# Local attention: the length of a query moves from the query to the exponential

### What does this kernel compute?

```python
q, k, v = split(shift_token(x) @ wqkv)            # 8 heads of 64 channels
q = q / clip(norm(q), 1e-12) * q_scale
k = k / clip(norm(k), 1e-12) * k_scale
q, k = rotary_xpos(q, k)                          # t * cos * s + rotate_half(t) * sin * s
sim = einsum('bhwid,bhwjd->bhwij', q * 8, k)      # windows of 64, looking one window back
attn = softmax(where(mask, -max, sim))
x = x + (attn @ v) @ wo
```

### What does the change do?

Raw q is rotated: VectorE takes the cosine product of q straight from PSUM, and ScalarE copies raw q to SBUF for GpSimd's sine products. The inverse lengths of q are kept for four tiles, GpSimd negates them, and the exponential takes them as its scale; its bias is the row minimum times the inverse length, a small product on VectorE. All four exponentials of a pair now wait for that product, and VectorE moves the scores ahead of inverting the sums of the pair before. The output projection waits for ScalarE's copy and VectorE's cosine product of q instead of the norms.

```diff
-                SS, RN = tb("w_ss", [P, 2, 2 * FH]), tb("w_rn", [P, 2, 2 * FH])
+                SS, RN, NRN = tb("w_ss", [P, 2, 2 * FH]), tb("w_rn", [P, 4, 2 * FH]), tb("w_nrn", [P, 4, FH])
...
                         def sines(T, m, n):
                             past(e, S["rT_psum"], 2 * (T - 1))
-                            e.wait_ge(S["qk_ready"], 2 * T + n + 1)
+                            e.wait_ge(S["k_ready"] if n else S["q_ready"], T + 1)
...
+                        def negate(T, m):
+                            wait_alone(e, S["rn_ready"], T + 1)
+                            e.tensor_scalar(NRN[:, m, :], RN[:, m, 0:FH], -1.0, 1.0, ALU.mult, ALU.mult).then_inc(S["nrn_ready"], 1)
...
                             prep(2, lambda T, m: sines(T, m, 0))
+                            prep(2, negate)
                             prep(2, lambda T, m: sines(T, m, 1))
...
+                        def raw_queries(T, m):
+                            past(e, S["rs_ready"], 4 * T - 2)
+                            e.activation(QK[:, 0:INNER], ps[:, QBANK, :], ACT.Copy).then_inc(S["q_ready"], 1)
...
                             past(e, S["pT_psum"], 2 * (2 * T + s - 3))
+                            e.wait_ge(S["bias_ready"], 2 * T + s + 1)
                             for j in range(4):
-                                e.wait_ge(S["s_moved"], 4 * (2 * T + s) + j + 1)
-                                e.activation(PR[:, t, s, j, to:to + n], SBS[:, s, j, 0:n], ACT.Exp, scale=-1.0,
-                                             bias=MN[:, m, s, j:j + 1], accum_out=SM[:, m, s, j:j + 1]).then_inc(S["p_ready"], 1)
+                                e.activation(PR[:, t, s, j, to:to + n], SBS[:, s, j, 0:n], ACT.Exp, scale=NRN[:, m, 4 * s + j:4 * s + j + 1],
+                                             bias=BI[:, m, s, j:j + 1], accum_out=SM[:, m, s, j:j + 1]).then_inc(S["p_ready"], 1)
...
                             prep(1, squares)
+                            prep(1, raw_queries)
                             pair(2, evac)
...
                             past(e, S["rs_ready"], 4 * T)
-                            for n in range(2):
-                                e.tensor_tensor(QK[:, n * INNER:(n + 1) * INNER].rearrange("p (h c) -> p h c", c=FD),
-                                                ps[:, QBANK + n, :].rearrange("p (h c) -> p h c", c=FD),
-                                                RN[:, m % 2, n * FH:(n + 1) * FH].unsqueeze(2).to_broadcast([P, FH, FD]), ALU.mult)\
-                                 .then_inc(S["qk_ready"], 1)
+                            e.tensor_tensor(QK[:, INNER:2 * INNER].rearrange("p (h c) -> p h c", c=FD),
+                                            ps[:, QBANK + 1, :].rearrange("p (h c) -> p h c", c=FD),
+                                            RN[:, m, FH:2 * FH].unsqueeze(2).to_broadcast([P, FH, FD]), ALU.mult).then_inc(S["k_ready"], 1)
 
                         def cosines(T, m, n):
-                            e.wait_ge(S["qk_ready"], 2 * T + n + 1)
+                            if n:
+                                e.wait_ge(S["k_ready"], T + 1)
+                            src = QK[:, INNER:2 * INNER] if n else ps[:, QBANK, :]
                             e.tensor_tensor(RC[:, n * INNER:(n + 1) * INNER].rearrange("p (h c) -> p h c", c=FD),
-                                            QK[:, n * INNER:(n + 1) * INNER].rearrange("p (h c) -> p h c", c=FD),
+                                            src.rearrange("p (h c) -> p h c", c=FD),
...
+                        def bias(T, m, s):
+                            e.wait_ge(S["s_moved"], 4 * (2 * T + s) + 4)
+                            e.tensor_tensor(BI[:, m, s, :], MN[:, m, s, :], RN[:, m, 4 * s:4 * s + 4], ALU.mult).then_inc(S["bias_ready"], 1)
...
                             prep(2, lengths)
+                            pair(0, move)
                             pair(1, invert)
-                            pair(0, move)
+                            pair(0, bias)
                             prep(2, norm)
...
                             e.wait_ge(S["yg_ready"], T + 1)
-                            past(e, S["qk_ready"], 2 * T)
+                            past(e, S["k_ready"], T)
...
                                 if not isinstance(T, int) or T + 5 <= NT:
-                                    e.wait_ge(S["qk_ready"], 2 * (T + 5))
+                                    e.wait_ge(S["q_ready"], T + 5)
+                                    e.wait_ge(S["rc_ready"], 2 * (T + 4) + 1)
```

More of the change, by code:

```diff
@@ L685, in window_attention @@
                 PT = tb("w_probsT", [P, 2, 4, TPB, P])
-                MN, SM = tb("w_min", [P, 4, 2, 4]), tb("w_sum", [P, 4, 2, 4])
+                MN, BI, SM = tb("w_min", [P, 4, 2, 4]), tb("w_bias", [P, 4, 2, 4]), tb("w_sum", [P, 4, 2, 4])
                 OT = tb("w_oT", [P, 2, NC, P])
                 names = ("zeroed tables yg_ready yT_psum hT_ready qk_psum v_psum sq_ready sum_ready ss_ready ln_ready rn_ready "
-                         "v_ready qk_ready rs_ready rc_ready r_ready rT_psum rT_ready s_psum s_moved p_ready ri_ready n_ready pT_psum "
+                         "v_ready q_ready k_ready nrn_ready bias_ready rs_ready rc_ready r_ready rT_psum rT_ready s_psum s_moved p_ready ri_ready n_ready pT_psum "
                          "pT_even pT_odd pv_done oT_ready o_psum y_ready").split()
@@ L781, in squares @@
                                 e.activation(SQ[:, n * INNER:(n + 1) * INNER], ps[:, QBANK + n, :], ACT.Square).then_inc(S["sq_ready"], 1)
+                        def raw_queries(T, m):
+                            past(e, S["rs_ready"], 4 * T - 2)
+                            e.activation(QK[:, 0:INNER], ps[:, QBANK, :], ACT.Copy).then_inc(S["q_ready"], 1)
                         def roots(T, m):
-                            rn = RN[:, m % 2, :]
+                            rn = RN[:, m, :]
                             e.wait_ge(S["ss_ready"], T + 1)
```

### Where does the old version spend its time?

How to read it: one execution, slowest core, us unless ns; L and a number is a source line. 1 busy time by engine, 2 the same in 40 slices (tenths; PEclk the granted TensorE clock), 3 DMA queues, 4 the chain that set the end, 5 groups by cost and what they waited for, 6 DMA issues and landing times. The chain is left out here.

```text
span 2113.5 us, 44750 instructions
## 1 busy us (share of the span) xinstructions
PE 1636.0 (77%) x11768; PEld 1217.4 (58%) x11768; DVE 1675.7 (79%) x4420; ACT 1396.8 (66%) x4344; POOL 1149.4 (54%) x1560
## 2 busy tenths in 40 slices
PE   3888888881899999796999998866666666666476
PEld 2666666660566666583666666664455455555365
DVE  4887777775899998545999996656699999999744
ACT  2988788884687777634777876546755555555545
POOL 1665565661577767104776764000189899999500
PEclk9999999995899999997999999988888888889788
DMA  5000000000000000000000000000233444334001
GB/s 157 18 2 2 2 2 2 1 2 0 1 1 0 0 0 1 1 0 0 2 0 0 0 0 2 1 0 4 86 139 142 152 144 153 145 139 159 20 12 40
DMA packets 28876, 80.90 MB, mean 38 GB/s; under 512 B 6868, under 2 KB 19264, under 8 KB 20416
## 3 DMA queue, kind: packets, MB, share of 16 engines
q1 hardware_dynamic: 28736, 79.44, 10.6%
HBM read 76.81 MB, written 2.62 MB: 38 GB/s over the span
## 5 line engine op out<-in xcount | busy, mean ns | idle before, releaser
L1571 PE MATMUL ps<-Y,ident 128*128 128x256 f32 x1024 | 293.0, 445 | 164.8 <-POOL Y L1455 98.9
L1571 PEld LDWEIGHTS ps<-Y,ident 128*128 128x128 f32 x1024 | 222.7, 225 | 231.4 <-POOL Y L1455 111.8
L760 POOL TENSOR_SCALAR w_probs<-w_probs,w_sum 128x192 f32<-128x192 f32 (+1 forms) x512 | 244.5, 496 | 190.8 <-DVE w_sum L894 190.6
L1497 ACT ACTIVATE ps<-m_dt,m_A 128x255 f32 (+1 forms) x512 | 213.3, 462 | 202.0 <-DVE ps L1528 134.3
L442 POOL TENSOR_SCALAR a_probs<-a_probs,a_sum 128x256 f32<-128x256 f32 x512 | 243.3, 495 | 168.2 <-DVE a_sum L544 168.0
L1449 POOL TENSOR_TENSOR Y<-m_bcb,m_du 128x1024 f32<-128x1024 f32 x128 | 301.1, 2369 | 31.2 <-PE ps L1571 30.5
L811 ACT ACTIVATE w_probs<-w_scores,w_min 128x192 f32<-128x192 f32 (+1 forms) x512 | 212.2, 417 | 100.5 <-DVE w_min L888 99.5
L483 ACT ACTIVATE a_probs<-a_scores,a_min 128x256 f32<-128x256 f32 x512 | 253.6, 501 | 19.2 <-DVE a_min L538 19.2
L538 DVE CUSTOM_DVE_ANT_0 a_scores<-ps,a_dist 128x256 f32<-128x256 f32 x512 | 186.5, 420 | 58.2 <-PE ps L622 32.5
L750 POOL TENSOR_TENSOR w_rs<-w_qk,w_xpos 128x256 f32<-128x256 f32 x256 | 207.3, 840 | 33.0 <-DVE w_qk L864 30.6
L1528 DVE TENSOR_TENSOR_SCAN ps<-ps,Y 128x1024 f32<-128x1024 f32 x96 | 219.7, 2289 | 3.1
(11 more groups left out here) (181 smaller groups left out, 3848.8 us busy)
## 6 DMA issues: line engine op xcount, KB each, us to landing
m_bcb<-m_bc_rows SPq DMA_DIRECT2D x64, 1024.0 KB, 4.6
X<-in_x SPq DMA_DIRECT2D x4, 512.0 KB, 6.6
out_x<-X SPq DMA_DIRECT2D x8, 256.0 KB, 2.3
w_qkv<-in_wqkv SPq DMA_DIRECT2D x2, 768.0 KB, 4.5
a_copies_in<-in_copies SPq DMA_DIRECT2D x1, 1024.0 KB, 7.2
g_w<-in_w SPq DMA_DIRECT2D x2, 341.0 KB
a_rope<-in_rope SPq DMA_DIRECT2D x1, 512.0 KB, 3.8
w_wo<-in_wo SPq DMA_DIRECT2D x2, 256.0 KB, 4.9
```

The lines of the kernel that those rows point to most:

```text
L760: e.tensor_scalar(pr, pr, SM[:, m, s, j:j + 1], 1.0, ALU.mult, ALU.mult).then_inc(S["n_ready"], 1)
L1497: e.activation(decay(k)[:, n * SEQ + 1:(n + 1) * SEQ], DT[:, ch, bass.ds(i, 1), 1:SEQ].rearrange("p a s -> p (a s)"), ACT.Exp, scale=A[:, ...
L1571: ins = e.matmul(ps[:, ABANK + m, ch * SEQ:(ch + 1) * SEQ], ident[:, :], HB[:, k % NH, n, :], start=(k == 0 and n == 0), stop=(k == NPC - ...
```

### How fast was the old version?

| | us |
|---|---|
| median of the runs | 2119.52 |
| profiled execution, its own time | 2115.32 |
| its span in the profile | 2113.5 |
| TensorE busy | 1636.0 (77%) |
| VectorE busy | 1675.7 (79%) |
| ScalarE busy | 1396.8 (66%) |
| GpSimd busy | 1149.4 (54%) |

### What was expected?

VectorE and TensorE shared the bound before; after, a ring of waits takes 11.1 us per tile for 10.0 (delays 1.2 plus 0.6, less 0.7 spare). Over 64 tiles 70 us, taken as 65: 2184 us, range 2145 to 2212.

### Faster or slower?

Change in run time: +4.9%.

The changed kernel takes 2221.07 us (median of 4 runs, 2220.20 to 2223.82) where the kernel before takes 2120.06: a ratio of 1.0487, 95% interval 1.0474 to 1.0500. It is slower by 101 us. The profiled execution took 2223.82 us, its span 2222.0.

A forecast was written before the change was run, and what follows sets the result against it.

The forecast's parts named there:

- The later exponentials: ScalarE, first pair: all four exponentials wait for fourth move, reciprocal and bias product, until about 767.8, 1.2 us later.
- a ring of waits: Attention tiles: moves, bias, exponentials, squares, lengths, other pair's moves and exponentials, keys' copy, scores; some 11.1 us per tile against 10.0.
- The 1.1: Added time per attention tile from later exponentials, 1.1 us; over 64 tiles 70 us.
- 1.2 and 0.6 us of delay: Later exponentials in a tile's two halves; in the 0.6 us half the queries' copy already holds them back.
- 0.7 us to spare: Slack per tile in the chain of waits between engines, subtracted from the delays; an estimate.
- The length of the exponentials: ScalarE's exponentials in attention: the forecast gave no term for a changed duration.
- the two small products: New VectorE work per tile, priced like the 173 ns reciprocals, against one 684 ns norm of q taken away.
- its own 65 us: Added time over 64 tiles, taken as 65 us instead of 70 because filling and draining differ.
- ScalarE's copy of q: New ScalarE work, about half of the squares' 1.05 us; over 2 us idle per tile, so work alone would not hurt.
- VectorE's saving: Attention tiles: one norm less and two small products more on VectorE, some 0.3 us less work per tile.
- the other side: Stage lag absorbs later exponentials, VectorE's 0.3 us per tile counts: near 2100 us; faster by over 0.3% given 0.09.

### Why was the prediction right in its direction and wrong in its time?

The forecast was slower, 2184 us with a range of 2145 to 2212; the kernel took 2221.07, 101 us more than before. Two causes make that up, and both sit at the exponential. All four exponentials of a half step wait for the last of VectorE's four moves of the scores out of PSUM and for the bias product; undoing that wait gave back 71 us. And each exponential reads its scale from a column and takes 92 ns longer; a constant scale gave back 47. Each costs more beside the other: alone the wait costs 55 us, and the scale alone cost the kernel before 21. With both undone and everything else of the change kept, the kernel took 2118.92 us, and nothing of the 101 was left.

- **The later exponentials: right in mechanism, and near in size partly by luck.** The prediction put 1.1 us per tile, 70 us in all, on a ring of waits from the moves over the bias, the exponentials, the squares and the lengths to the other half step's moves. With the scale made constant and the new wait kept, the kernel took 2173.70 us; with the wait undone as well, 2118.92: the wait costs 55 us by itself, 0.86 us per tile. With the scale in a column it costs 71 us (2221.07 against 2150.49), of which the three later moves make about 50 and the reciprocal and the product about 20. The 1.1 was 1.2 and 0.6 us of delay in the two halves of a tile, less 0.7 us to spare. In the traces the first exponential of a half step starts, counted from its first move, 0.97 and 0.57 us later than before (means of 64 tiles), and the spare time was about 0.4 us: both were put too high, and these two errors cancel in part. The sum also counted the reciprocal as added after the moves, and not that the moves no longer stand behind it; before, it began 0.20 us ahead of them. What that gave back was not tried apart.
- **The length of the exponentials: left out, and this is the step that failed.** The sum took their durations over from the kernel before and priced only the copy of q and the two small products. In the trace after they take 536 ns for 444 and 482 for 390, eight per tile, 0.73 us. With the new wait in place that counts in full: the constant scale alone brought 47.4 us back. The forecast without this term was 2184; with its own 65 us and these 47 it would have been 2232.
- **The spare time of the ring: too high.** The prediction took 0.7 us per tile as spare, an estimate for which it gave no row. The kernel before with nothing but the column scale, 0.73 us more per tile, already took 2141.09 us for 2120.20: 21 of 47 us came through, so about 0.4 us were spare.
- **ScalarE's copy of q: the size right, that it would not hurt only in part.** It was priced at about half of 1.05 us and took 579 ns. With wait and scale undone and the copy kept the kernel took 2118.92 us, a ratio of 0.9992 [0.9979, 1.0004] to before. But with the column scale and the old wait, the kernel after took 2150.49 us and the kernel before 2141.09: there the copy and the other small parts of the change cost 9 us together. The copy was not tried apart.
- **VectorE's saving: right that it does not decide, but it was not the 20 us that the other side was given.** In the kernel with wait and scale undone VectorE was busy 86.48 us of 100 instead of 92.41, which is about 0.6 us per tile and not 0.3: the two cosine products became shorter too, from medians of 847 (q) and 792 ns (k) to 681 and 684. The time stayed all the same. TensorE was busy 96.59 of 100 there, and VectorE's wait for the output projection ahead of the residual grew from 2.1 to 5.7 us in the same 100.

### What carries over to other kernels?

Moving a factor from wide data into an exponential's scale takes a product off one engine, but look at what the exponential then waits for: here four waits, which let VectorE's four moves of the scores and ScalarE's four exponentials overlap, became one wait for all four moves and a product, worth 55 to 71 us of 2120. Price the operand's form too, per instruction and times the count, when small instructions stand on the ring that sets the pace: 92 ns on eight exponentials per tile were worth 21 to 47 us here. And look at the next engine before relieving a busy one: taking 0.6 us per tile from VectorE, busy 92% of the stretch, brought nothing here while TensorE was busy 96%.

### What did the runs show of the hardware that was not expected?

An ACTIVATE of 128 or 192 columns whose scale moved from a constant to a 128x1 column took 92 ns longer at either width, in the kernel after (482 and 536 ns) as in the kernel before with that edit alone (483 and 536 ns, for 390 and 444).

In the kernel before both operands of VectorE's cosine products, 128x512, lay in SBUF. All 64 products of q ran beside GpSimd's sine products and took 835 to 919 ns; two of k, with no work of GpSimd beside them, took 685 and 686. After, the product of q reads PSUM and takes 680 to 682 ns, and GpSimd's longest sine product fell from 1187 to 742 ns. The min/median/max of these two lines (q and k in one, before), before:

```profile
L871 DVE TENSOR_TENSOR w_rc<-w_qk,w_xpos x128: 685/844/1256, 522.4 to 1287.5; 128x512 f32<-128x512 f32 x128
```

```profile
L750 POOL TENSOR_TENSOR w_rs<-w_qk,w_xpos x256: 712/725/1187, 522.0 to 1286.3; 128x256 f32<-128x256 f32 x128
```

and after:

```profile
L881 DVE TENSOR_TENSOR w_rc<-ps,w_xpos x64: 680/681/682, 524.1 to 1387.5; 128x512 f32<-128x512 f32 x64
L881 DVE TENSOR_TENSOR w_rc<-w_qk,w_xpos x64: 683/685/889, 525.3 to 1392.4; 128x512 f32<-128x512 f32 x64
```

```profile
L750 POOL TENSOR_TENSOR w_rs<-w_qk,w_xpos x256: 712/725/742, 522.1 to 1390.9; 128x256 f32<-128x256 f32 x128
```

The Trainium skill, on the page "GPSIMD Engine Reference", section "Specifications", has GpSimd's SBUF interfaces shared with VectorE, with contention when a VectorE instruction reads two inputs from SBUF. The trace agrees for the sine products, on few cases: after, q's product mostly runs at another time, but the four that still ran beside a sine product took 680 to 681 ns, while two of k's, with both inputs in SBUF, took 752 and 889 there. So most of q's gain may come from the other time and not from PSUM. Beside GpSimd's scaling of the probabilities, k's products took up to 972 ns before and at most 693 after, which this does not explain; neither cause was tried apart.
